# Graph attention on eight cores: half of the probabilities turned by VectorE and DMAs instead of TensorE

### Which function is being tuned?

```python
def layer(x, adj, Wq, Wk, Wv, Wo):              # x, adj: (16, 512, 512); 16 heads of 32
    h = jnp.maximum(_layernorm(x, axis=-1), 0.0)
    q, k, v = (split_heads(h @ W.T) for W in (Wq, Wk, Wv))
    a = jnp.einsum('bhnd,bhmd->bhnm', q, k) * 512 ** -0.5 + (adj + adj)[:, None]
    row_nonzero = jnp.any(a != 0, axis=-1, keepdims=True)
    a = jnp.where(row_nonzero, a, -jnp.inf)
    p = jax.nn.softmax(a, axis=-1)
    p = jnp.where(jnp.isnan(p), 0.0, p)
    o = jnp.einsum('bhnm,bhmd->bhnd', p, v)     # then (B, N, D)
    return x + o @ Wo.T
```

### What does the change do?

In the first seven chunks the first eight units of a chunk (row tiles 0 and 1) are no longer transposed on TensorE. VectorE turns each of the unit's 32x32 blocks in place in the grid (one instruction, SBUF to SBUF) and writes it to `turned`, ordered by the quadrant it has to go to. When a chunk's eight units are turned, sixteen DMAs of 128 KB carry quadrant i's block r to quadrant r's place i of `swapped`, and the weighted sum reads from there. The second half of a chunk, and the whole last chunk, still go by TensorE; their copies are shared out by two short lists (3 of 8 by VectorE in a chunk). The ring has six places instead of eight, `pT` half its size, the output weights come in four pieces through a small stage of their own, and the plans of projections, weighted sums and finishing steps are laid anew. Fourteen unused products stand between the first transposes.

```diff
-RING = 8
+RING = 6
+BLOCK_LAGS = (4, 4, 4, 3, 3, 3, 2, 2)
+COPIES_BY_VECTOR = (1, 4, 6)
+LAST_COPIES_BY_VECTOR = (1, 3, 5, 7, 9, 11, 13, 14)
...
-WEIGH_AT = 5
+WEIGH_BLOCKS_AT, WEIGH_AT, WEIGH_LAST_AT = 13, 8, 5
-ROUND_WO_AT = 9
+ROUND_WO_AT = (53, 54, 61, 62)
+KEEP_WARM = (1, 7, 3, 3)
...
-        pT = sb("pT", [P, 4, PER, N])
+        turned = sb("turned", [P, QUADS * HALF * N // QUADS])
+        swapped = sb("swapped", [P, QUADS * HALF * N // QUADS])
+        pT = sb("pT", [P, 2, PER, N])
+        by_quad = [t.rearrange("p (q w) -> p q w", q=QUADS) for t in (turned[:, :], swapped[:, :])]
+        turned_by_unit = turned[:, :].rearrange("p (q u m b) -> p u m q b", q=QUADS, u=HALF, m=NT)
+        swapped_by_head = swapped[:, :].rearrange("p (q t j m b) -> p j m t q b", q=QUADS, t=2, j=PER, m=NT)
...
+        def by_blocks(g):
+            return g // CU < last and g % CU < HALF
...
+            def exchange(n):
+                sp.wait_ge(blocks_T, (n + 1) * HALF)
...
+                    sp.wait_ge(pv, weighed(n - 1, 2))
+                for r in range(QUADS):
+                    for i in range(QUADS):
+                        sp.dma_start(by_quad[1][r * BLOCK:(r + 1) * BLOCK, i], by_quad[0][i * BLOCK:(i + 1) * BLOCK, r]).then_inc(
+                            exchanged[r], 16)
...
             fill_stack(0, 1)
+            exchange(0)
             fill_stack(0, 2)
+            exchange(1)
             fill_stack(0, 3)
+            exchange(2)
             fill_stack(1, 0)
...
+                blocks = n < last and first == 0
+                if blocks:
+                    for r in range(QUADS):
+                        pe.wait_ge(exchanged[r], (n + 1) * QUADS * 16)
...
+                        moving = swapped_by_head[:, j, m] if blocks else probs_of[:, at, j, m * P:(m + 1) * P]
...
+            unused_products(WARM_UP)
             for nt in range(NT):
+                unused_products(KEEP_WARM[nt])
                 transpose_h(0, nt)
...
-                if 0 <= slot - LAG < SLOTS:
+                if 0 <= slot - LAG < SLOTS and not by_blocks(slot - LAG):
                     transpose_probs(slot - LAG)
...
+            def turn_blocks(g):
+                n, u = divmod(g, CU)
+                dve.wait_ge(probs, g + 1)
...
+                if n and u == 0:
+                    for r in range(QUADS):
+                        dve.wait_ge(exchanged[r], n * QUADS * 16)
+                nc.vector.transpose(turned_by_unit[:, u], ring[:, g % RING, :]).then_inc(blocks_T, 1)
...
+                for u, lag in enumerate(BLOCK_LAGS):
+                    if (slot - lag) % CU == u and 0 <= slot - lag < last * CU:
+                        turn_blocks(slot - lag)
```

More of the change, by code:

```diff
@@ L31 @@
 COPY_LAG = 4
-RING = 8
+RING = 6
 FIRST_SLOT = -AHEAD - 1
-QK_PLAN = {(0, 1): ((-3, 2, 1, 2), (0, 1, 1, 3)), (0, 2): ((3, 6, 11, 14), (5, 8, 13, 14)),
[3 rows of a table removed]
[L46 to L52, removed]
+BLOCK_LAGS = (4, 4, 4, 3, 3, 3, 2, 2)
+COPIES_BY_VECTOR = (1, 4, 6)
+LAST_COPIES_BY_VECTOR = (1, 3, 5, 7, 9, 11, 13, 14)
+QK_PLAN = {(0, 1): ((-3, (5, 5, 2), 0, 1), (-1, (2, 5, 5), 2, 3)),
[6 rows of a table added]
+V_PLAN = {(1, 0): (22, (4, 0, 0, 5, 3), 27), (1, 1): (26, (1, 3, 2, 3, 2, 1), 32),
+          (1, 2): (42, (1, 2, 3, 3, 2, 1), 48), (1, 3): (47, (2, 3, 3, 3, 1), 52)}
+O_PLAN = {(0, 0): (75, (3, 2, 3, 3, 1), 80), (0, 1): (79, (1, 3, 2, 3, 3), 84),
+          (0, 2): (95, (1, 2, 3, 3, 3), 100), (0, 3): (99, (1, 0, 0, 2, 0, 0, 4, 5), 107)}
 LAST_O_PLAN = {0: (114, 116, 123, 128), 1: (119, 121, 124, 132), 2: (125, 126, 133, 134), 3: (125, 127, 138, 140),
                4: (131, 131, 135, 141)}
[L57 to L62, removed]
-WEIGH_AT = 5
-ROUND_WO_AT = 9
+NORM_PLAN = ((9, 13), (10, 14), (11, 15), (12, 16))
+HT_PLAN = ((17, 18, 19), (18, 19, 20), (19, 20, 21), (21, 22, 23))
+WEIGH_BLOCKS_AT, WEIGH_AT, WEIGH_LAST_AT = 13, 8, 5
+FINISH_AT = {"invert": 4, "spread": 7, "copy": 8, "normalise": 9, "round": 9}
+FINISH_LAST_AT = {"invert": 4, "spread": 5, "copy": 6, "normalise": 7, "round": 7, "split": 8}
+ROUND_WO_AT = (53, 54, 61, 62)
 WARM_UP = 11
+KEEP_WARM = (1, 7, 3, 3)
 def graph_attention(nc, x, adj, wq, wk, wv, wo, out):
@@ L85, in graph_attention @@
     STACK_DMAS = 3
+    BLOCK = 32
+    QUADS = P // BLOCK
+    HALF = 2 * PER
+    WO_STAGES = 2
     assert (B, N, D, HD, NT, KT, PER, CHUNKS, CU) == (2, 512, 512, 32, 4, 4, 4, 4, 16)
@@ L96, in sem @@
             return ctx.enter_context(nc.semaphore(name))
-        w_hi = {k: sb(f"w{k}_hi", [P, CHUNKS, KT, P] if k in "qk" else [P, KT, D], F32R) for k in "qkvo"}
-        w_lo = {k: sb(f"w{k}_lo", [P, CHUNKS, KT, P] if k in "qk" else [P, KT, D], F32R) for k in "qkvo"}
+        w_hi = {k: sb(f"w{k}_hi", [P, CHUNKS, KT, P] if k in "qk" else [P, KT, D], F32R) for k in "qkv"}
+        w_lo = {k: sb(f"w{k}_lo", [P, CHUNKS, KT, P] if k in "qk" else [P, KT, D], F32R) for k in "qkv"}
+        w_hi["o"], w_lo["o"] = w_hi["v"], w_lo["v"]
+        wo_stage = sb("wo_stage", [P, WO_STAGES, D])
         qk_stack = [sb(f"qk_stack{i}", [3 * HD, 2, PER, N], F32R) for i in range(2)]
@@ L141, in graph_attention @@
         w_first_in = {k: sem(f"w{k}_first_in") for k in "qk"}
-        w_in = {k: sem(f"w{k}_in") for k in "qkvo"}
+        w_in = {k: sem(f"w{k}_in") for k in "qkv"}
+        wo_in = [sem(f"wo_in{i}") for i in range(WO_STAGES)]
+        exchanged = [sem(f"exchanged{r}") for r in range(QUADS)]
         resid_in = [sem(f"resid_in{nt}") for nt in range(NT)]
@@ L177, in graph_attention @@
         probs_T = sem("probs_T")
+        blocks_T = sem("blocks_T")
         pT_copied = sem("pT_copied")
@@ L199, in staged @@
             width = KT * P
-            return stage[:, "qkvo".index(k)].rearrange("p j n -> p (j n)")[:, first * width:last * width].rearrange(
-                "p (c k m) -> p c k m", c=last - first, k=KT)
+            start = "qk".index(k) * CHUNKS * width
+            return swapped[:, start + first * width:start + last * width].rearrange("p (c k m) -> p c k m", c=last - first, k=KT)
+        staged_v = turned[:, :KT * D].rearrange("p (k d) -> p k d", k=KT)
         def unit(g):
@@ L216, in graph_attention, with weigh_offset, weighs_at @@
         finishes = [(n, 0, NT) for n in range(last)] + [(last, 0, 2)] + singles
[L218 to L223, removed]
+        def weigh_offset(n, first):
+            if n == last:
+                return WEIGH_LAST_AT
+            return WEIGH_AT if first else WEIGH_BLOCKS_AT
+        def weighs_at(slot):
+            return [i for i, (n, first, end) in enumerate(weighs) if n * CU + end * PER - 1 + weigh_offset(n, first) == slot]
@@ L225, in weighed, with offsets, finish_at @@
+        def offsets(n):
+            return FINISH_LAST_AT if n == last else FINISH_AT
+        def finish_at(slot, step):
+            return [i for i, (n, _, end) in enumerate(finishes)
+                    if step in offsets(n) and n * CU + end * PER - 1 + offsets(n)[step] == slot]
         def weighed(n, end):
             return sum((m, stop) <= (n, end) for m, _, stop in weighs)
-        def weighed_before(group):
-            n, nt = divmod(group - 4, NT)
-            return next(i + 1 for i, (m, first, end) in enumerate(weighs) if m == n and first <= nt < end)
+        def by_blocks(g):
+            return g // CU < last and g % CU < HALF
@@ L235, in copied_by_act, with block_turns, pe_turns @@
+        def block_turns(g):
+            return sum(by_blocks(i) for i in range(g + 1))
+        def pe_turns(g):
+            return g + 1 - block_turns(g)
         def copied_by_act(g):
-            return g in ACT_COPIES
+            return g % CU - HALF not in COPIES_BY_VECTOR if g // CU < last else g % CU not in LAST_COPIES_BY_VECTOR
         def last_copies(g):
-            by_act = sum(copied_by_act(i) for i in range(g + 1))
-            return (pT_copied_act, by_act), (pT_copied, g + 1 - by_act)
+            by_pe = [i for i in range(g + 1) if not by_blocks(i)]
+            by_act = sum(copied_by_act(i) for i in by_pe)
+            return (pT_copied_act, by_act), (pT_copied, len(by_pe) - by_act)
@@ L243, in copied, with pT_of, pT_free @@
         def copied(g):
             return last_copies(g)[0 if copied_by_act(g) else 1]
+        def pT_of(g):
+            n, nt, j = g // CU, g % CU // PER, g % PER
+            return (last_pT if n == last and nt < 2 else pT[:, :, :, :])[:, nt % 2, j, :]
+        def pT_free(engine, g):
+            n, nt = g // CU, g % CU // PER
+            if n == last and nt < 2:
+                for r in range(QUADS):
+                    engine.wait_ge(exchanged[r], n * QUADS * 16)
+            elif n:
+                engine.wait_ge(pv, weighed(n - 1, NT))
@@ L291, in share @@
         def share(slots, slot):
-            first, count = slots[:2]
+            first, counts = slots[:2]
             at = slot - first
-            return range(at * STEPS // count, (at + 1) * STEPS // count) if 0 <= at < count else range(0)
```

(141 more changed lines are left out.)

22 lines of the change are left out of this document (10 added, 12 removed), and 9 rows, old and new, of the table QK_PLAN.

### What does the profiler show before the change?

One profiled execution on the slowest core, in us unless ns is written; L12 is line 12 of the kernel. 1 busy time (PEld: TensorE's weight loads), 2 busy tenths in 40 slices (PEclk: granted clock), 3 DMA queues, 4 the chain that ended last, 5 costly groups with the idle time before them and its releaser, 6 DMA issues.

```text
span 233.9 us, 4944 instructions; the slowest of 8 cores (231.1 to 233.9 us)
## 1 busy us (share of the span) xinstructions
PE 225.3 (96%) x1674; PEld 178.2 (76%) x1674; DVE 156.6 (67%) x412; ACT 165.6 (71%) x384; POOL 64.5 (28%) x70
## 2 busy tenths in 40 slices
PE   7699999979999999999999999999999999999995
PEld 7498888848787778778787878787878787778784
DVE  3833036978868945877686857686676379979453
ACT  2446337898879975767796787776579777979640
POOL 3443806187153012201500360322131320112000
PEclk9769999999999999999999999999999999999999
DMA  5992888820730650000187027605700077300013
GB/s 142 220 383 62 205 221 299 204 68 0 180 92 1 143 129 1 4 0 0 41 192 223 1 59 184 208 1 120 197 28 21 16 175 223 127 3 3 3 48 135
DMA packets 13321, 25.49 MB, mean 109 GB/s; under 512 B 2160, under 2 KB 2416, under 8 KB 13040
## 3 DMA queue, kind: packets, MB, share of 16 engines
q1 hardware_dynamic: 13296, 25.17, 40.6%
HBM read 10.49 MB, written 2.10 MB: 54 GB/s over the span
## 4 chain that ended last, share of the span: by engine, by line
PE 86%; ACT 4%; DVE 4%; issue 2%; DMA 2%; POOL 0%; SPq 0%; DVEq 0%; ACTq 0%
PE proj_ps L404 24%; PE t_ps L516 22%; PE o_ps L545 13%; PE s_ps L508 12%; PE proj_ps L483 7%; PE s_ps L483 2%; DMA rows<-in_x 2%; PE s_ps L404 2%; ACT ring L783 2%; PE s_ps L422 2%; PE t_ps L526 1%; ACT pT L796 1%; DVE ring L634 1%; DVE stats L592 1%; PE t_ps L495 0%
## 5 line engine op out<-in xcount | busy, mean ns | idle before, releaser
L783 ACT ACTIVATE ring<-ring,neg_max 128x512 f32<-128x512 f32 x128 | 92.0, 720 | 22.5 <-DVE neg_max L634 22.3
L634 DVE CUSTOM_DVE_ANT_0 ring<-s_ps,adj_sb 128x512 f32<-128x512 f32 x128 | 85.2, 684 | 19.8 <-PE s_ps L508 18.7
L516 PE MATMUL t_ps<-ident,ring 128*128 128x128 f32 x512 | 76.8, 273 | 2.1 <-ACT pT L796 2.1
L516 PEld LDWEIGHTS t_ps<-ident,ring 128*128 128x128 f32 x512 | 62.7, 140 | 18.2 <-ACT ring L783 2.8
L647 DVE COPY pT<-t_ps 128x512 f32<-128x512 f32 x59 | 40.7, 690 | 30.9 <-PE t_ps L516 29.7
L508 PE MATMUL s_ps<-qk_stack 96*128 96x512 f32 x128 | 60.6, 477 | 0.0
L796 ACT ACTIVATE pT<-t_ps 128x512 f32<-128x512 f32 x69 | 40.3, 586 | 11.2 <-PE t_ps L516 11.2
L888 POOL TENSOR_TENSOR r_row<-r_small 128x512 f32<-128x512 f32 (+2 forms) x10 | 8.7, 872 | 76.2 <-DVE r_small L664 76.2
L508 PEld LDWEIGHTS s_ps<-qk_stack 96*128 96x128 f32 x128 | 24.2, 189 | 6.4 <-issue 4.5
L783 ACT ACTIVATION_READ_ACCUMULATOR ring<-ring,neg_max 128x1 f32 x128 | 24.5, 191 | 0.0
L545 PE MATMUL o_ps<-pT,rows 128*32 128x256 f32 (+1 forms) x288 | 15.7, 358 | 0.0
(11 more groups left out here) (104 smaller groups left out, 319.8 us busy)
## 6 DMA issues: line engine op xcount, KB each, us to landing
qk_stack<-qk_parts SPq DMA_DIRECT2D x96, 128.0 KB, 2.4
rows<-in_x SPq DMA_DIRECT2D x8, 256.0 KB, 5.5
adj_sb<-in_adj SPq DMA_DIRECT2D x8, 256.0 KB, 4.2
v_first<-in_x SPq DMA_DIRECT2D x8, 256.0 KB, 3.2
out<-v_first SPq DMA_DIRECT2D x7, 256.0 KB, 2.1
pT<-in_wv SPq DMA_DIRECT2D x1, 1024.0 KB, 10.5
pT<-in_wo SPq DMA_DIRECT2D x1, 1024.0 KB, 8.9
pT<-in_wq SPq DMA_DIRECT2D x1, 768.0 KB, 11.9
```

Source lines behind the costliest of these rows:

```text
L516: mm = nc.tensor.transpose(t_bank("p", g)[:, m * P:(m + 1) * P], ring[:, g % RING, m * P:(m + 1) * P], ident[:, :])
L634: nc.vector.tensor_tensor_reduce(ring[:, g % RING, :], s_ps[:, g % (AHEAD + 1), :], adj_sb[:, nt, :], -2.0, 3e38, ALU.add, ALU.min, neg_ma ...
L783: nc.scalar.activation(ring[:, g % RING, :], ring[:, g % RING, :], ACT.Exp, bias=neg_max[:, g % UNITS:g % UNITS + 1], scale=-1.0, accum_ou ...
```

### What were the times without the change?

| | before |
|---|---|
| time, median | 236.35 us |
| time of the profiled execution | 235.69 us |
| span in the profile, slowest core | 233.9 us |
| TensorE busy | 225.3 us (96%) |
| VectorE busy | 156.6 us (67%) |
| ScalarE busy | 165.6 us (71%) |
| GpSimd busy | 64.5 us (28%) |
| share of the 16 DMA engines, queue 1 | 40.6% |
| mean granted TensorE clock, slowest core | 0.985 |

### Did it help?

Slower: a run takes 4.8% more time than it did.

The changed kernel takes 248.72 us (median of 4 runs, 246.42 to 252.06) against 236.43 us (236.29 to 237.35): ratio 1.0479, interval 1.0396 to 1.0561. The profiled execution took 252.06 us and counts as a slow run, 2.3% above the fastest, so the ratio rests on the other three (median 248.13 us). Core 3 is its slowest core (span 250.2 us); the others span 241.1 to 244.4 us, so core 1 (241.1 us) is read beside it.

The account below looks back on a forecast made before the run. TensorE was taken to bound the kernel, busy 96% of it. 236.35 - 24.6 (transposes) + 3 (VectorE waits) + 1 (late exchange) - 1 (t_ps waits) = 214.75, about 214.8 us; 8 times in 10 between 209.5 and 222.5.

Parts of the forecast that it names:

- the 1 us allowed: At the weighted sum: exchange DMAs share a queue with the stack transfers, so a late landing may stall it, 1 us.
- the 3 us allowed: First half of a chunk: VectorE has 684 + 690 ns in nearly every slot, so some waits appear, 3 us.
- the 1 us that was to come back: On TensorE: its waits on copies of t_ps go with the transposes and give back 1 us.
- 10 us for 2.1 MB at 200 GB/s: Exchange of a chunk: sixteen DMAs move 2.1 MB; at the 200 GB/s seen, about 10 us.
- ten slots of 1.5 us: Room for the exchange: some ten slots of 1.5 us between the last block transpose and its use.
- taken as 690 ns: On VectorE: a 128x512 block transpose, not in the trace, taken like a 690 ns copy; 56 add 38.6 us.
- 174.5 forecast: VectorE's need over the kernel: 156.6 - 20.7 + 38.6 = 174.5 us, still below TensorE's 200.7.
- The 24.6 us by the chain: On TensorE: 56 units' transposes leave, at the chain's 0.44 us a unit, 24.6 us.
- The way to the other side: Block transpose takes 1.5 us, VectorE needs 220 us plus waits, exchange late: 242 us; slower by over 0.2% had 0.07.
- 236.35 - 24.6: Whole kernel: 236.35 us start of the sum, less 24.6 us of transposes leaving TensorE, before waits and what comes back.

### Why the prediction of a gain was wrong

**What happened.** The forecast was 214.8 us; 248.72 us was measured. The main cause is that the weighted sum waits for the exchange of quadrants, the sixteen DMAs that complete the block transposes, which comes late. With the exchange left out the kernel took 229.62 us; with its sixteen DMAs issued, to HBM, and not awaited, 229.47 us. So the wait costs about 18 us, and the kernel is slower only because of it. By the ratios to the kernel before, forecast and result are 33 us apart: 17 are this wait beyond the 1 us allowed, 6 are VectorE's block transposes beyond the 3 us allowed, and 10 stay open, the 1 us that was to come back among them.

**The step that failed: 1 us for the late exchange.** The prediction took 10 us for 2.1 MB at 200 GB/s, held that against ten slots of 1.5 us, and allowed 1 us of stall. The runs show about 18 us in its place. Three things are missing from that step.
- The exchange has less slack than that. SyncE starts a DMA every 0.62 us, and the last of sixteen lands 2.4 us after its issue begins when nothing is ahead of it, so 11.7 us at best. The room was 13.3 us, ten slots of 1.3 us. That still fits: in chunks 0 to 2 TensorE waited 0.24 us at most, on any core of the profiled run. But 1.6 us of slack is all there is.
- Other transfers are ahead on the DMA engines. In chunk 3, with 1 MB of loads of weights and adjacency just ahead, the last landing took 11.64 us and the whole exchange 21.0, with the DMA engines full at 188 GB/s; TensorE waited 3.8 to 8.5 us, by core. The transfer rate was about right, but the bytes ahead were not counted. With half of the bytes the exchange of chunk 3 made TensorE wait 0.7 us at most, so it is the transfers and not the issues that are late there; that the loads make the backlog is read from the trace, and no run moved them.
- One queue issues in order. An exchange also starts late when a stack, a load or a store stands ahead of it, by 1.6 us in chunk 5 of core 1 and by 2.3 to 2.4 us in chunk 6 on all cores, where TensorE then waited 3.0 to 4.3 us.

With sixteen DMAs of half size the kernel took 236.44 us, with eight of full size 229.13 us, as fast as with none. So the bytes (11.0 us by the ratios) and the number of issues (7.7 us at equal bytes) both count, and an exchange of half the bytes, issued in 5 us, costs nothing.

The Trainium skill, "DMA: Bandwidth & Descriptors", section "Anatomy of one DMA — SWDGE (gpsimd) path", gives each DMA of the path it measures a fixed part of about 2.0 us whatever its size. For the DMAs that SyncE issues here, the trace's 2.4 us for 128 KB and 2.0 us for 64 KB, from the start of the issue, agree with such a floor; the 0.58 us for which the issuing engine is held is part of them for the last DMA, and is paid one after another by those before it.

**A cost that the prediction had not in mind: the clock.** After TensorE stood idle for 7.97 us, the weighted sum of 32 matmuls took 3.64 us instead of 1.93, a median of 634 ns instead of 379 for a matmul, and the granted clock from 120 to 150 us is 0.83, a mix of 2.4 and 1.2 GHz (0.67 from 140 to 148 us). The Trainium skill describes this under "TensorE: Matmul & The Clock Gate", section "HAM oscillation — how this bites in real kernels": waits on a DMA bring the clock down to half, and the work after them runs slow. The trace agrees. TensorE's idle time that ended with a landing of the exchange adds up to 11.8 to 16.3 us a core in the profiled run; how much of the 18 us is the clock and how much the wait was not separated.

**VectorE: the price of one was right, the allowance was not.** A block transpose was taken as 690 ns and took 697, and the busy time of VectorE came out at 170.2 us against 174.5 forecast. The prediction allowed 3 us for waits on it. Without an exchange, cutting the transposes down to a strip of 128x32 in the first two chunks took the kernel from 229.62 to 225.63 us, and in all seven to 220.38 us, so they cost some 9 us or more. In chunks 0 and 1 they meet the row statistics of the second sample, VectorE is busy 27.17 of 28 us and TensorE's clock drops to 0.88. An average share of 68% hid that. The Trainium skill, "VectorE: DVE Perf Modes", section "The three transpose paths", says that VectorE turns only 32x32 blocks and not the whole; here the 9 us of VectorE are the smaller part of the price, and the 18 us of the exchange that has to follow are the larger.

**What was right.** The 24.6 us by the chain (0.44 us a unit, not the 0.60 of the busy time) are of the right size for what TensorE was freed of. In chunks 2 to 6, with 40 of the 56 units, 17.6 us of it fall due. Without an exchange these chunks take 16.0 us less than before, and with the block transposes cut down besides 20.7 us less. The new plans moved other work between chunks, so no run has this term by itself. The way to the other side that the prediction named, 242 us with a block transpose of 1.5 us and a late exchange, came partly true: the exchange did come late, but not because of a slow block transpose.

**What stays open.** With no exchange and the block transposes cut down everywhere the kernel took 220.38 us, 8.6 us above 236.35 - 24.6. In the chunk times this sits in chunks 0 and 1 (47.2 us against 45.0 before, where 16 units fewer on TensorE should have saved 7.0) and 7 (23.7 against 19.9). The new plans move TensorE's projection and output work there, and the ring has six places instead of eight; neither was tried by itself. Nor was an exchange tried that is whole and less late: issued from two queues, in fewer and larger DMAs, ahead of the loads, or with its use placed later.

### What carries over to other kernels?

When work leaves the bounding engine for a chain of engines, price the new chain end to end: issues one after another on their queue, then the landing of the last, then what stands ahead in the queue and on the DMA engines, and hold that against the time until the consumer is ready at the new pace. A replacement that adds a late wait to the bounding engine can cost more than the gain it brings (here 18 us against 7), in idle time and in the slower clock after it. Here half of the bytes took most of the wait away, and half of the DMAs as well took the rest; where the trace has other loads ahead of a transfer that is waited for, count them into its time. And an engine's load has to be read in the stretch where the new work meets what is already there.

### What did the runs show of the hardware?

- A DMA of 32 rows from SBUF to SBUF held SyncE for 592 ns at 128 KB (4 KB a row) and 591 ns at 64 KB on core 4, and for 576 and 575 ns on core 1: the issue time didn't go by the bytes.
- 112 DMAs and 14.7 MB more, unawaited, changed nothing (229.47 against 229.62 us).
- VectorE's transpose of 128x512 float32 took 697 ns, though it writes 32-column pieces far apart; the copy of the same size out of PSUM took 690 ns. TensorE's weighted sum read those scattered pieces at 379 ns a matmul at full clock, as it did `pT`.
